# GpSimd softens two of every four query groups, and three smaller reorderings around it

**Trace summary.** One profiled execution on the slowest core, in us unless ns is written; L12 is line 12 of the kernel. 1 busy time (PEld: TensorE's weight loads), 2 busy tenths in 40 slices (PEclk: granted clock), 3 DMA queues, 4 the chain that ended last, 5 costly groups with the idle time before them and its releaser, 6 DMA issues.

```text
span 1708.4 us, 35266 instructions
## 1 busy us (share of the span) xinstructions
PE 1566.2 (92%) x12686; PEld 1087.7 (64%) x12686; DVE 1114.1 (65%) x2378; ACT 842.6 (49%) x1372; POOL 746.5 (44%) x627
## 2 busy tenths in 40 slices
PE   4659999999999999995898756999999999999997
PEld 3535758485857666674787744584857576666756
DVE  7888584857576766427898887646565555546451
ACT  5645454444444444436775764444444444444452
POOL 7503524343434434136876642443434444352503
PEclk9999999999999999998999755999999999999999
DMA  8764716262534435127896561562524344342502
GB/s 262 257 191 125 145 43 131 62 130 54 121 68 103 79 93 85 13 27 170 177 217 145 187 179 33 130 113 75 117 62 105 69 98 76 91 97 70 90 4 31
DMA packets 278134, 184.71 MB, mean 108 GB/s; under 512 B 176552, under 2 KB 264752, under 8 KB 278064
## 3 DMA queue, kind: packets, MB, share of 16 engines
q1 hardware_dynamic: 247344, 141.15, 31.0%
q0 software_dynamic: 30720, 42.62, 16.4%
HBM read 91.43 MB, written 55.06 MB: 86 GB/s over the span
## 4 chain that ended last, share of the span: by engine, by line
PE 82%; DVE 9%; ACT 3%; issue 2%; POOL 2%; DMA 1%; SPq 0%; DVEq 0%; ACTq 0%; POOLq 0%
PE bank L1818 49%; PE bank L1830 25%; PE bank L1908 1%; ACT xt L828 1%; PE bank L1765 1%; PE bank L1797 1%; PE bank L1708 1%; DVE bank L353 1%; PE bank L1879 1%; PE bank L1804 1%; DVE xn L1153 1%; DVE xn L1300 1%; PE bank L1891 1%; DVE bank L1565 1%; PE bank L1719 1%
## 5 line engine op out<-in xcount | busy, mean ns | idle before, releaser
L1422 DVE SCALAR_TENSOR_TENSOR unit_buf<-bank,sc_cur,xn 128x512 f32<-128x512 f32 (+1 forms) x384 | 253.6, 660 | 367.1 <-PE bank L1818 345.7
L1818 PE MATMUL bank<-xT,rows 128*128 128x512 f16 (+1 forms) x2304 | 477.7, 343 | 1.5 <-ACT xT L935 1.5
L1818 PE MATMUL bank<-xT,w_u 128*128 128x512 f16 (+1 forms) x2304 | 478.0, 344 | 0.0
L879 ACT ACTIVATE xn<-bank,sc_cur 128x512 f32<-128x512 f32 (+1 forms) x384 | 235.8, 614 | 399.8 <-PE bank L1818 386.8
L1830 PE MATMUL bank<-w_d,xs 128*128 128x256 f16 x3840 | 423.4, 273 | 0.0
L1830 PEld LDWEIGHTS bank<-w_d,xs 128*128 128x128 f16 x3840 | 375.1, 98 | 46.6
L1818 PEld LDWEIGHTS bank<-xT,w_u 128*128 128x128 f16 x2304 | 225.5, 98 | 189.9
L1818 PEld LDWEIGHTS bank<-xT,rows 128*128 128x128 f16 x2304 | 216.5, 97 | 162.9 <-DVE w_u L1117 2.5
L503 POOL DMA_INDIRECT gat<-rows_d,id_next x160 | 169.8, 1061 | 262.3 <-issue 201.3
L1428 DVE TENSOR_TENSOR xs<-unit_buf,xs 128x512 f16<-128x512 f32 (+1 forms) x384 | 227.6, 593 | 1.6
L885 ACT ACTIVATE xs<-unit_buf 128x512 f16<-128x512 f32 (+1 forms) x384 | 211.7, 551 | 30.2 <-DVE unit_buf L1422 30.2
(11 more groups left out here) (241 smaller groups left out, 1574.0 us busy)
## 6 DMA issues: line engine op xcount, KB each, us to landing
rows_d<-rows SPq DMA_DIRECT2D x32, 512.0 KB, 4.3
raw_gu<-in_L_ffn_wg SPq DMA_DIRECT2D x16, 1024.0 KB, 6.5
raw_gu<-in_L_ffn_wu SPq DMA_DIRECT2D x16, 1024.0 KB
raw_d<-in_L_ffn_wd SPq DMA_DIRECT2D x16, 1024.0 KB, 5.3
x_d<-xs SPq DMA_DIRECT2D x1, 8192.0 KB, 32.7
out_x<-xs SPq DMA_DIRECT2D x16, 512.0 KB, 3.8
xs<-in_L_attn_x SPq DMA_DIRECT2D x7, 1024.0 KB, 7.6
xs<-x_d SPq DMA_DIRECT2D x13, 512.0 KB, 4.7
```

The lines of the kernel that those rows point to most:

```text
L879: act.activation(act_s[:, u % 2, 0:w], bank[u % 2][:, 0:w], ACT.Silu, scale=sc_cur[:, 3:4]).then_inc(S.s_ready, 1)
L1422: dve.scalar_tensor_tensor(h32[:, u % HB, 0:w], bank[2 + u % 2][:, 0:w], sc_cur[:, 4:5], act_s[:, u % 2, 0:w], mult, mult).then_inc(S.h32_ ...
L1818: mm = pe.matmul(bank[2 * m + u % 2][:, 0:wide(u)], wgu[m][:, w, k, f * P:(f + 1) * P], xT[:, a * KD + k, SPAN[c]], start=(j == 0 and k == ...
```

**Timings so far.**

| | us |
|---|---|
| time, median of 3 runs | 1709.37 (1707.99 to 1709.86) |
| time of the profiled execution | 1710.15 |
| its span in the trace | 1708.4 |
| attention in the trace, about | 778 to 933 |
| busy in the whole span: TensorE | 1566.2 (92%) |
| VectorE | 1114.1 (65%) |
| ScalarE | 842.6 (49%) |
| GpSimd | 746.5 (44%) |

**Computes.**

```python
def _L0_attn_ref(x, Wq, bq, Wk, bk, Wv, bv, Wo, bo):     # x is layer-normed, H = 16, d_head = 16
    s = (d_head ** 0.5) ** (-0.25)
    q = _split_heads(x @ Wq + bq)
    v = _split_heads(x @ Wv + bv)
    q = softmax(q, axis=-1) * s
    k = softmax(q, axis=-2) * s
    ctx = einsum('bhnd,bhne->bhde', k, v)
    attn = einsum('bhnd,bhde->bhne', q, ctx)
    return attn.transpose(0, 2, 1, 3).reshape(B, N, D) @ Wo + bo
...
x = x + 0.5 * ffn(layernorm(x), router_w, wg, wu, wd)    # 8 experts, top 2, with a capacity
x = x + attn(layernorm(x), Wq, bq, Wk, bk, Wv, bv, Wo, bo)
x = x + 0.5 * ffn(layernorm(x), router_w, wg, wu, wd)
```

**Patch.** In the groups j = 0 and 2 of batches 1 to 3 (six of the sixteen groups), VectorE no longer multiplies the exponentials by the reciprocals. It scales the sums by 1 / (HS * QTOP), writes their reciprocals to a buffer `qinv` in SBUF, and GpSimd does the product. GpSimd does it at the head of its step, and the `queries_low` of the group before, which stood at the end of the previous step, comes after it. ScalarE copies the summed products (`products_out`) before `queries_hi` instead of after it. VectorE does `m2_ctx` (the masked products) before the statistics of a later group instead of after. At the start of attention TensorE runs 14 spin matmuls ahead of the queries of group (0, 1), before it waits for `center` of the group (0, 0); it ran 9 after that wait and a wait for `at.lo`.

```diff
--- before.py
+++ after.py
@@ -194,6 +194,7 @@
         wo32 = sb("wo32", [P, KD, D], f32)
         wq16 = sb("wq16", [P, 2, KD, D], f16)
         bq_b = sb("bq_b", [P, D], f32)
+        qinv = sb("qinv", [P, G4 * H], f32)
         bq_max = sb("bq_max", [2, 1], f32)
         wq_last = sb("wq_last", [P, D], f32)
         wv_last = sb("wv_last", [P, D], f32)
@@ -381,6 +382,12 @@
             s = j + 1
             return [quad(b, s + n) for n in (3, 2, 1, 0, -1, -1 - QUADS)]
 
+        def softened(b, j):
+            return 2 * STEPS + 2 * (b - 1) + j // 2 + 1
+
+        def soft_on_pool(b, j):
+            return b > 0 and j % 2 == 0
+
         def nothing(n):
             pass
 
@@ -565,6 +572,11 @@
                     pool.tensor_tensor(at_rows[j][:, part, D:2 * D - 1], xn[:, j % 2, part, 0:D - 1],
                                        at_rows[j][:, part, 0:D - 1], sub).then_inc(at.lo, 1)
 
+            def soften(b, j):
+                pool.wait_ge(sems[0].stat_ready, softened(b, j))
+                q3 = qb[:, j % 2].rearrange("p t (h d) -> p (t h) d", d=DH)
+                pool.tensor_tensor(q3, q3, bc(qinv[:, :], 2, DH), mult).then_inc(at.qs, 1)
+
             def queries_low(b, j):
                 pool.wait_ge(at.qhi, QUADS * b + j + 1)
                 pool.tensor_tensor(qrow[:, j % 2, :, D:2 * D], qb[:, j % 2], qrow[:, j % 2, :, 0:D],
@@ -592,11 +604,15 @@
                     power(1, j)
                     keys_low(0, j)
                     norm_low(1, j - 1)
-                    queries_low(0, j)
+                    if j < QUADS - 1:
+                        queries_low(0, j)
 
             def body(b, steps):
                 for j in steps:
-                    far, _, _, now, _, _ = quads(b, j)
+                    far, _, following, now, past, _ = quads(b, j)
+                    if now and soft_on_pool(*now):
+                        soften(*now)
+                        queries_low(*past)
                     if quad(b, j + 5):
                         power(*quad(b, j + 5))
                     last = isinstance(b, int) and b == B - 1
@@ -608,7 +624,7 @@
                         norm_low(*far)
                     if last and j >= QUADS - 3:
                         ffn_power(sems[1], j - (QUADS - 3))
-                    if now:
+                    if now and not (following and soft_on_pool(*following)):
                         queries_low(*now)
 
             ffn(sems[0], x1_d)
@@ -1019,9 +1035,10 @@
                         m2_hi(b - 1)
                     if now:
                         keys_exp(*now)
-                        queries_hi(*now)
                     if j == QUADS - 1:
                         products_out(b)
+                    if now:
+                        queries_hi(*now)
                     if far:
                         norm_hi(*far)
 
@@ -1564,11 +1581,16 @@
                 dve.wait_ge(at.ex, QUADS * b + j + 1)
                 ch.step(dve.tensor_reduce(qsum, heads_of(j), AX.X, add))
 
-            def invert_sums():
-                ch.mark(dve.reciprocal(qsum, qsum))
+            def invert_sums(b, j):
+                if soft_on_pool(b, j):
+                    ch.step(dve.tensor_scalar(qsum, qsum, 1.0 / (HS * QTOP), None, mult))
+                    dve.reciprocal(qinv[:, :], qsum).then_inc(sems[0].stat_ready, 1)
+                else:
+                    ch.mark(dve.reciprocal(qsum, qsum))
 
             def soften(b, j):
-
+                if soft_on_pool(b, j):
+                    return
                 q3 = heads_of(j)
                 ch.wait()
                 dve.scalar_tensor_tensor(q3, q3, HS * QTOP, bc(qsum, 2, DH), mult, mult).then_inc(at.qs, 1)
@@ -1612,7 +1634,7 @@
                     center(0, j)
                     stats(1, j)
                     sum_heads(0, j)
-                    invert_sums()
+                    invert_sums(0, j)
                     soften(0, j)
 
             def body(b, steps):
@@ -1625,12 +1647,12 @@
                         center(*now, (1,) if m is not None and j == 1 else (0, 1))
                     if last and j == QUADS - 2:
                         first_norm(ch_b, parts_b)
-                    if quad(b, j + 5):
-                        stats(*quad(b, j + 5))
                     if chain:
                         if in_batches(b - 2):
                             finish(b - 2, QUADS - 1, (1,))
                         m2_ctx(m)
+                    if quad(b, j + 5):
+                        stats(*quad(b, j + 5))
                     if done and j == 1:
                         finish(done[0], 0)
                     if now:
@@ -1639,7 +1661,7 @@
                         m2_sums(m)
                         m2_out(m)
                     if now:
-                        invert_sums()
+                        invert_sums(*now)
                     if chain:
                         m2_top(m)
                     if now:
@@ -1861,6 +1883,8 @@
 
             def queries(b, j, k, halves=(0, 1)):
                 q = QUADS * b + j
+                if (b, j, k) == (0, 1, 0):
+                    spin(bank[4], wq16[:, 0].rearrange("p k d -> p (k d)"), 14)
                 wait_for(pe, at.cent, q)
                 if halves[0] == 1:
                     pass
@@ -1869,9 +1893,6 @@
                     spin(bank[4], wq16[:, 0].rearrange("p k d -> p (k d)"), 7)
                     pe.wait_ge(xt_first, 16)
                 elif k == 0 or opens(b, j):
-                    if (b, j) == (0, 1):
-                        pe.wait_ge(at.lo, 3)
-                        spin(bank[4], wq16[:, 0].rearrange("p k d -> p (k d)"), 9)
                     pe.wait_ge(xt_in[j % 2], turned_by((b, j)))
                 for t in halves:
                     for n, (a, w) in enumerate(HALVES):
```

**Effect.** The edit hardly moved the run time (+0.38%).

| | before | after |
|---|---|---|
| time, median, us | 1709.62 (1707.99 to 1710.93, 8 runs) | 1715.63 (1713.29 to 1718.87, 8 runs) |
| ratio after / before | | 1.0038, 95% interval 1.0027 to 1.0049 |
| time of the profiled execution, us | 1710.15 | 1717.27 |
| span in the trace, us | 1708.4 | 1715.6 |
| busy: TensorE | 1566.2 | 1569.8 |

The kernel is slower by 6 us, within the range and on the side that the sum gave, but three times as much as the sum. What came, slower by over 0.2%, had a chance of 0.30 in the prediction; the outcome that it held likeliest, within 0.2%, did not come. VectorE has 5.1 us less to do and GpSimd 14.5 us more.

What follows compares the result with a forecast made beforehand. The prediction took VectorE as close to full in attention (19.53 of 20 us). Five groups about 0.7 us later each, (3, 2) 0.8 earlier and the start 0.5 earlier gave about 2 us more: 1711.3 us, between 1705.0 and 1716.5.

Steps and rivals of the forecast that it cites:

- the sum: Forecast total over the six changed groups and the start of attention: about 2 us more.
- What decides is the wait of the next subtraction for the low part: After group (3, 0), the next group's subtraction waits for GpSimd's low part: starts 1.3 us later instead of 1.0 earlier.
- Part is hidden: the exponentials started only at 906.29, behind other work of ScalarE: After group (3, 0), ScalarE's other work hides part of the delay; the products' copy loses about 1.1, wins 1.04 back.
- Up to 6.1 us less work on the busiest engine.: VectorE in six groups: a 1.22 us product leaves, a scaling estimated at 0.2 comes, up to 6.1 us less work.
- GpSimd's norm parts, the transposes and queries slide as well: In attention, GpSimd's load grows to 17.4 us for two groups against 16.7, so these come later; no separate size.
- (3, 2) at 0.8 earlier: Group (3, 2) gains 0.8 us, since statistics and a norm fill VectorE there.
- five groups at 0.7: Five of the six changed groups each come about 0.7 us later.
- the start at -0.5: Start of attention comes 0.5 us earlier by an earlier warm TensorE.
- The strongest way to the other side: the subtraction never waits, and VectorE's 1.0 us counts in all six groups, 1704 us.: GpSimd has slack enough beside M2, so the kernel takes about 1704 us; faster by over 0.2% had chance 0.20.

**Why the sum came out on the right side and too small.**

**The main cause.** The move of the six products is the cause: with all of them back on VectorE and the rest of the change kept, the kernel took 1709.25 us, ratio to before 1.0004 (0.9995 to 1.0013). The product stands on a closed path: reciprocals, product, two exponentials of the keys, three copies on ScalarE, the next group's exponentials, sums, reciprocals. On GpSimd it takes 1.93 us instead of 1.21, with 0.27 for the scaling ahead of it. The keys' exponentials so start 2.04 us after the reciprocals' end instead of 1.29, and ScalarE's fixed order hands that to the next group: about 1.0 us for each group j = 0. With the products on VectorE and ScalarE held up by 0.54 us ahead of those exponentials, the kernel took 1713.18 us, 3.9 more, though neither VectorE nor GpSimd had anything to add; about 2 of the 3.9 can be seen as delays in its trace. With GpSimd's product kept but most of its added load and of the wait behind it taken off, it stayed at 1716.08, and there the chain of waits runs through the product of all six groups. So the late product is enough for a large part of the loss.

It is not the only path. In the changed kernel's own profile GpSimd's load is as long, and the profile puts it last. The chain of waits of that execution from group (2, 2) to the copies ahead of (3, 1): start us, us, what.

```profile
886.99 1.93 POOL gat L578
888.92 2.10 POOL unit_buf L582
...
892.26 2.09 POOL w_d L587
894.35 2.10 POOL rows L572
...
896.60 6.25 DMA w_u<-rows
...
902.98 2.78 PE bank L1900 x24
905.76 2.63 PE bank L1912 x24
...
908.91 1.05 ACT unit_buf L995
```

The product of (2, 2), the low parts of queries and keys and that of the norm stand one behind the other on GpSimd, and then come the transpose, the query matmuls and the key matmuls, which end at 908.39. The path by the product of (3, 0) and ScalarE's exponentials ends at 908.38. At (1, 1) a late transpose and slow query matmuls were last, by 0.5 us, and at (2, 1) the wait for the low part, by 0.4.

**"What decides is the wait of the next subtraction for the low part": the step that failed.** The wait was forecast well: the product starts 0.07 us after the reciprocals, the low part ends 4.1 us after them, and the subtraction started 4.21 after them instead of 3.15. But it decided next to nothing. With a third query buffer, so that the subtraction need not wait for that low part, it started 1.79 us after them and the kernel still took 1716.23 us; at most 0.28 us was gained at a group. Before the change the subtraction began 2.41 us ahead of its exponentials and needed 1.29 of them, so most of a delay of 1.06 was hidden from the start. The sizes were near: 2.13 was assumed for the product and 0.2 for the scaling, 1.93 and 0.23 were measured.

**"Part is hidden: the exponentials started only at 906.29, behind other work of ScalarE": seen, and read the wrong way round.** I took ScalarE's other work as a place in which lateness vanishes, and of the later product I priced only the copy behind it. Before the change that work began at 902.02, right behind the product's end at 901.98, and ran without a gap to 906.29. A full queue hides what comes beside it, here the subtraction, and passes on whatever is late at its head, here the product.

**"Up to 6.1 us less work on the busiest engine."** The work went (1.21 for 0.23 plus a handoff, six times; VectorE's busy time fell by 5.1 us) and came back as idle time, since other engines mostly ended last in these groups. In the changed kernel VectorE waited 6.3 us for GpSimd's low parts between 755 and 940 us, and 6.8 us for the output matmuls between 843 and 935 us.

**"GpSimd's norm parts, the transposes and queries slide as well": named, not priced.** They do, and in the chain above they are last by 0.01 us, a tie. With the product cut in two so that ScalarE started on time, the kernel stayed at 1716.51 us, because the query matmuls then waited 2.6 us for a late transpose and ran at a granted clock of 0.72. There are two nearly equal paths here, and the removal of one leaves the other. How the rest of the loss divides between them I can't say.

**TensorE's clock.** It was not in the sum. Before, the granted clock was 1.00 around both later M2 steps; after, 0.89 in 866 to 882 us and 0.87 in 907 to 920, between the two levels of 2.4 and 1.2 GHz. The windows of both kernels, PE, PEld, DVE, ACT and POOL busy, clock, DMA share, GB/s; before:

```profile
866.00:882.00 16.00, 13.25 (x112) 11.19 (x111) 15.27 (x34) 11.85 (x17) 10.79 (x7) 1.00 0.98 222
907.00:920.00 13.00, 11.66 (x100) 9.97 (x100) 11.52 (x23) 5.05 (x6) 7.64 (x4) 1.00 0.71 162
```

After:

```profile
866.00:882.00 16.00, 13.19 (x97) 10.55 (x95) 13.18 (x29) 11.44 (x15) 12.08 (x10) 0.89 1.10 251
907.00:920.00 13.00, 11.09 (x80) 8.91 (x79) 9.99 (x22) 7.05 (x9) 7.78 (x4) 0.87 0.79 176
```

TensorE had idled for late transposes (1.2 and 1.9 us) before these M2 steps and for the maximum of M2 (2.2 us at most) in them; with all products on VectorE it idled 2.2 us for the maximum in batch 2 too, without a fall. In batch 1 the clock fell before the change as well as after it (0.78 and 0.73 from 832 to 838 us), and after it also from 820 to 826 us, to 0.72 against 1.00 before. The next groups paid: between the reciprocals of (2, 1) and (2, 2) lie 11.28 us against 10.12 with all products on VectorE, between (3, 1) and (3, 2) 11.37 against 9.45; 0.26 of each difference is the scaling. With the third buffer the clock kept 1.00 at the later place, and that interval was 9.71. In the other kernels with products on GpSimd, and in the one with ScalarE's copy alone, the clock fell below 1.00 around one or both of the later M2 steps too. I take the fall for a follower of the lateness, not for a cause by itself, but the runs do not separate them: how much of the 6 us is the clock stays open.

**"(3, 2) at 0.8 earlier".** It was 0.64 later: the reciprocals of (3, 2) and (3, 3) are 10.97 us apart against 10.33. The norm of the following layer, which I thought would fill VectorE, needs a power from GpSimd, and that stands behind product and low parts. Timeline of the changed kernel:

```profile
931.20 2.13 POOL L587 TENSOR_TENSOR w_d<-xT,w_d 128x1024 f16<-128x1024 f32 x1
...
933.28 1.00 POOL L532 TENSOR_TENSOR rstd<-rstd,mhalf 128x4 f32<-128x4 f32 x1
...
934.32 0.17 DVE L1150 TENSOR_TENSOR bank<-bank,rstd 128x4 f32<-128x4 f32 x1 [1.48 <-POOL rstd L532]
```

**The sum.** I had five groups at 0.7, one at -0.8, the start at -0.5: 2 us. Against the kernel with all products on VectorE, the eleven intervals from the reciprocals of (1, 0) to those of (3, 3) grew by 8.3 us (115.20 - 106.86): by 1.8, 1.0 and 0.9 behind the three groups j = 0, by 0.2, 1.2 and 1.9 between (b, 1) and (b, 2), by -0.3, 0.4 and 0.6 behind the groups j = 2, and by 0.3 twice ahead of (2, 0) and (3, 0), the scaling. The 0.2 and -0.3 of batch 1 come of a stretch of low clock in the kernel compared with; against the kernel before they are 1.1 and 0.4. So 1.1 to 1.9 us each were lost between (b, 1) and (b, 2), for which the sum had no term, and 0.9 to 1.0 instead of 0.7 behind the groups j = 0 of batches 2 and 3. The start was 2.2 us shorter than before in the profiled executions, but two kernels with the same instructions up to there were only 0.4 shorter and 0.2 longer, so I count no firm gain. That the measured time still lies in the range owes something to the range's width: it is 0.9 us below its upper end.

**"The strongest way to the other side: the subtraction never waits, and VectorE's 1.0 us counts in all six groups, 1704 us."** With the third buffer the first half came true, and the kernel took 1716.23 us: the second did not follow.

**What to carry to other kernels.**

Before work is moved to a slower engine, follow its result, not the engine that it leaves: if the next engine in the chain is idle until that result comes and then busy until it feeds the loop again, the whole longer duration plus the handoff is paid each time. A queue without gaps behind a step is no slack for that step, only for what arrives beside it; read what ended the idle time at the queue's head. And where two paths are within a microsecond, the removal of one shows little: add the suspected delay alone to the good kernel as well, and read the chain of waits of the slow kernel itself, not only of its variants.

**What the runs showed of the hardware.**

GpSimd's product of 128x1024 f32 by 64 broadcast reciprocals took 1.93 us, VectorE's 1.21: 1.6 times as long, where its subtractions with an f16 operand took 2.13. The Trainium skill, "GPSIMD Engine Reference", section "Engine selection", gives about 2 times for elementwise operations of two inputs; the trace bears out the direction, with less.

When VectorE made a product of two SBUF operands at the same time, GpSimd's took 2.97 us in all six cases (2971 to 2976 ns) and VectorE's own stayed at 1.22. The difference of 1.04 is near the 1.17 us by which the two would have overlapped (864.35 to 865.52). The Trainium skill, "SBUF — State Buffer", section "Who interferes with whom", says that a VectorE instruction with two SBUF inputs contends with a GpSimd instruction that reads SBUF, and that the loser blocks fully instead of sharing. By that rule GpSimd waited for VectorE's product to end; the trace agrees with it in size.
